# An embedding, attention and feed-forward block: TensorE's loop over batches 1 to 5 is written out

## The chip, the cores and the metric

The kernel runs on one core of a Trainium2 chip. A core has five engines that run programs of their own and meet at semaphores: TensorE (PE: matrix products and transposes, results in PSUM), VectorE (DVE), ScalarE (ACT), GpSimd (POOL) and SyncE (SP, which here only starts transfers). Sixteen DMA engines move data between HBM and the core's memory (SBUF). The metric is the device time of one execution, in microseconds.

## What is computed

Eight images and eight texts give 8 sequences of 708 tokens with 128 channels. Each goes through attention with relative positions and a feed-forward part on a low band:

```
h = patches(x) @ w.T + b                              # 196 image tokens
h = concatenate([h, take(table, x_txt)], axis=1)      # + 512 text tokens = 708
# attention on layernorm(h), 8 heads of 16 channels
content = einsum('bhnd,bhmd->bhnm', q + u_bias, k)
pos_score = relative_shift(einsum('bhnd,mhd->bhnm', q + v_bias, p))
attn = softmax((pos_score + content) * scale, axis=-1)
h = h + (attn @ v) @ Wproj + bproj
# feed-forward on layernorm(h)
ll, lh, hl, hh = haar_dwt2(layernorm(h))
ll_new = gelu(interp(ll) @ fc1_w.T + fc1_b) @ fc2_w.T + fc2_b
h = h + haar_idwt2(ll_new, lh, hl, hh)
```

All inputs and outputs are float32.

## The kernel before

The work of a batch is cut in 48 **slots** (`SLOTS_B`): 2 groups of 4 heads, 6 steps of 128 query rows (the last has 68), and the 4 heads of the group. In slot n of batch b TensorE does the following, each of it for another slot of the pipeline:

- `score_positions` (L687) for slot n + 18 (`LEAD`): the position scores of a head's 128 rows against all 708 positions, 2 matmuls into `ps_pos`. ScalarE copies them to `raw` (L917) and starts, every second slot, a store to a buffer in HBM, `scratch_raw` (L926).
- `score_keys` (L699) for slot n: the content scores, 2 matmuls into `ps_key`. By then SyncE has loaded the stored position scores again with the relative shift in the addresses, one tile `s_shifted` for each step of 4 slots (L373, 3 buffers in a ring). VectorE adds the two and takes the row's maximum (L1162), then subtracts it (L1166).
- `turn` (L711) for slot n - 2 (`LAG`): 6 transposes of the scores into `ps_turn`; ScalarE takes the exponential (L937).
- `weigh` (L726): 4 matmuls per slot in 6 of 8 slots, the probabilities of the 8 slots before times v.

Beside it every slot may carry a side job from a table: the projections of the next batch, the output projection and the feed-forward part of the batch before, the embedding and the normalisation of the batch after the next. For the last, GpSimd loads the patches (L432) and gathers the text rows (L439) of batch b + 2 at the start of batch b, so batches 6 and 7 have none of this.

The order on each engine is the order in which the program is written; nothing plans it. Each engine runs batch 0, then a loop (`Fori`) over batches 1 to 5 whose body is one batch, then batches 6 and 7. The loop's body is written once with the batch as a register, so a wait on a count that depends on the batch needs register work ahead of it: `count` gives a number for a batch that is a number, and a register's expression in a loop. `exists` leaves out jobs of batches that there aren't; in batches 1 to 5 all of them exist. `side["emptied"]` remembers what the next user of the shared bank `ps_side` has to wait for, and is set by hand ahead of the loop's body and after it.

The steps of the prediction touch TensorE's loop (L811, in the profile the line of its branch), the first matmul of a batch (L687), SyncE's load of the shifted tile (L373) and VectorE's wait for it (L1162).

Of the kernel before, what the change touches and what calls it, by code (L numbers as in the profile page):

```python
# [40 lines left out]
BATCH = 8  # L41
# [126 lines left out]
def count(b, per, n):  # L168

    value = b * per + n  # L170
    return None if isinstance(value, int) and value <= 0 else value


def exists(b, n=0, per=1):

    return not isinstance(b, int) or 0 <= b * per + n < BATCH * per


def layer(nc, io, out):
# [3 lines left out]
    with ExitStack() as ctx:  # L183
# [6 lines left out]
        def sem(name):  # L190
            return ctx.enter_context(nc.semaphore(name))
# [111 lines left out]
        emptied = {job: sem(f"emptied_{job}") for job in SIDE}  # L303
# [24 lines left out]
        def reached(job, b, i=0):  # L328

            return count(b, SIDE[job], i + 1)  # L330
# [239 lines left out]
        def _(pe):  # L570

            side = {"emptied": None}
# [31 lines left out]
            def turn_normed(b, a):  # L604
                fill("norm_turn", b, a)
                pe.wait_ge(normed_ok, count(b, 1, 1))
                for i in range(3):
                    last = pe.transpose(three(TP)[:, i, :], normed[:, 3 * a + i, :], ident[0:TP, 0:TP])
                last.then_inc(filled["norm_turn"], 1)
# [68 lines left out]
            def score_positions(b, n, bank=ps_pos, before=0):  # L678

                g, t, hh = n // SLOTS_U % UNITS, n // GROUP % STEPS, n % GROUP  # L680
                if t in (0, STEPS // 2) and hh == 0:
                    pe.wait_ge(q_in[g][t // (STEPS // 2)], count(b, 16 * SLOTS, 16 * SLOTS * (n // SLOTS_B + 1)))
                if (used := count(b, SLOTS_B, n - before)) is not None:
                    pe.wait_ge(pos_read, used)
                rows = rows_of(t)
                for a in range(2):
                    last = pe.matmul(bank[0:rows, a, 0:HALF], q_pack[g][:, hh, t * ROWS:t * ROWS + rows],  # L687
                                     pos_pack[:, g * GROUP + hh, a * HALF:(a + 1) * HALF], start=True, stop=True)
                last.then_inc(pos_scored, 1)

            def score_keys(b, n):
                g, t, hh = n // SLOTS_U, n // GROUP % STEPS, n % GROUP
                if t == 0 and hh == 0:
                    pe.wait_ge(k_in[g], count(b, 16 * SLOTS, 16 * SLOTS))
                if (used := count(b, SLOTS_B, n)) is not None:
                    pe.wait_ge(summed, used)
                rows = rows_of(t)
                for a in range(2):
                    last = pe.matmul(ps_key[0:rows, a, 0:HALF], q_pack[g][0:PACKED, hh, t * ROWS:t * ROWS + rows],  # L699
                                     k_pack[g][:, hh, a * HALF:(a + 1) * HALF], start=True, stop=True)  # L700
                last.then_inc(key_scored, 1)
# [29 lines left out]
            def tail(b, n):  # L731
                if exists(b, n - LAG, SLOTS_B):
                    turn(b, n - LAG)
                j = n % THIRD - PV_FROM
                if 0 <= j < TILES and exists(b, n - THIRD, SLOTS_B):
                    weigh(b, n // THIRD - 1, j)

            def side_jobs(b, n):

                before, next_, after = exists(b - 1), exists(b + 1), exists(b + 2)  # L740
                if next_ and n in AT_PROJ:
                    project(b + 1, AT_PROJ.index(n))
                if before and n in AT_HEADS:
                    turn_heads(b - 1, AT_HEADS.index(n))
                if before and n in AT_BACK:
                    turn_back(b - 1, AT_BACK.index(n))
                if before and n in AT_OUT:
                    project_out(b - 1, AT_OUT.index(n))
                if after and n in AT_EMB:
                    embed(b + 2, AT_EMB.index(n))  # L750
                if after and n in AT_EMB_TURN:
                    turn_embedding(b + 2, AT_EMB_TURN.index(n))
                if before and n == AT_LOW:
                    turn_low(b - 1)
                if before and n in AT_FC1:
                    widen(b - 1, AT_FC1.index(n))
                if before and n in AT_FC2:
                    narrow(b - 1, AT_FC2.index(n))
                if next_ and n in AT_V:
                    project_v(b + 1, AT_V.index(n))  # L760
                if after and n in AT_NORM_TURN:
                    turn_normed(b + 2, AT_NORM_TURN.index(n))

            def batch(b):
                for n in range(SLOTS_B):
                    if exists(b, n + LEAD, SLOTS_B):
                        score_positions(b, n + LEAD)
                    score_keys(b, n)
                    tail(b, n)
                    side_jobs(b, n)  # L770
# [31 lines left out]
            for n in range(LEAD):  # L802
# [4 lines left out]
                    turn_embedding(1, n - EARLY_TURN)  # L807
                if n >= LEAD - 2:
                    turn_normed(1, n - LEAD + 2)
            batch(0)  # L810
            with pe.Fori(1, BATCH - 2) as b:  # L811
                side["emptied"] = (emptied["norm_turn"], reached("norm_turn", b + 1, 1))
                batch(b)
            side["emptied"] = (emptied["norm_turn"], reached("norm_turn", BATCH - 1, 1))
            batch(BATCH - 2)
            batch(BATCH - 1)
            last_b = BATCH - 1
            for n in range(SLOTS_B, SLOTS_B + THIRD):
                tail(last_b, n)
# [496 lines left out]
```

## Times and profile before

| | us |
|---|---|
| runs (3): median, lowest, highest | 1026.72, 1026.23, 1036.06 |
| the profiled execution, its own time | 1034.68 |
| its span, first to last instruction | 1032.8 |
| busy in the span: TensorE / VectorE / ScalarE / GpSimd | 883.7 / 718.3 / 693.3 / 271.7 |
| mean granted clock of TensorE, share of full speed | 0.913 |
| moved by DMA | 293.45 MB, mean 284 GB/s |

The granted clock has two levels, 2.4 GHz (1.0) and 1.2 GHz (0.5); a mean between them says how the stretch was shared. The first slot of batch 0 starts at 92.91 us of the span by VectorE's first L1162, and its last batch ends near 1000; in between, the eight batches follow each other without a pause in the plan. "Releaser" in a row is what ended an engine's idle time; "issue" means that the profile shows nothing that the engine waited for. A DMA share can read a little over 1, since times of packets that overlap are added.

### The profile page before, as it was taken

Reading aid. Unit: us, or ns where it says so; the run is one execution under the profiler, and the core shown is the slowest. Engines: PE = TensorE matmul, PEld = TensorE weight load, DVE = VectorE, ACT = ScalarE, POOL = GpSimd, SP = SyncE. Lnnn points to the kernel's source line nnn. Section 1 sums busy time; section 2 is a strip of 40 time slices with the busy share of each in tenths; the row PEclk is TensorE's granted clock in tenths of the full one; section 3 lists DMA queues with packets and bytes.
Section 4 is the critical chain, followed back from the end, with each engine's and each line's share of the span. In section 5 each row is a group of like instructions: output and inputs, shape, how many; then the busy total and the mean of one; then the engine's idle time right before and its main releaser. Section 6 shows DMA issues by size and latency. Waiting matters only on the chain.

```text
span 1032.8 us, 20970 instructions
## 1 busy us (share of the span) xinstructions
PE 883.7 (86%) x7026; PEld 559.0 (54%) x7026; DVE 718.3 (70%) x1390; ACT 693.3 (67%) x994; POOL 271.7 (26%) x210
## 2 busy tenths in 40 slices
PE   4356899899998999799998999799999989899854
PEld 2133455555565656465664656465665656565532
DVE  1304778779786887579785887579788886788651
ACT  2335767877875878587875878587878876675521
POOL 5444301343125221423125221433122210101012
PEclk8555989999998999899998999899999998898995
DMA  4279999999899998899898998899899998999300
GB/s 103 55 230 339 340 320 324 338 366 330 297 302 276 349 356 248 301 338 351 293 302 267 359 357 248 295 338 357 292 298 346 350 324 253 344 340 317 96 16 14
DMA packets 131973, 293.45 MB, mean 284 GB/s; under 512 B 17098, under 2 KB 37176, under 8 KB 131888
## 3 DMA queue, kind: packets, MB, share of 16 engines
q1 hardware_dynamic: 73776, 150.72, 45.5%
q10 hardware_dynamic: 49152, 130.70, 36.3%
q0 software_dynamic: 8960, 10.80, 3.9%
q8 instruction: 65, 1.06, 0.4%
q14 instruction: 20, 0.16, 0.0%
HBM read 139.91 MB, written 133.58 MB: 265 GB/s over the span
## 4 chain that ended last, share of the span: by engine, by line
PE 57%; DVE 11%; DMA 10%; issue 8%; ACT 7%; POOL 3%; SPq 2%; ACTq 0%; DVEq 0%; POOLq 0%
PE ps_turn L711 17%; PE ps_out L726 11%; PE ps_key L699 10%; PE ps_pos L687 9%; DMA s_shifted<-scratch_raw 7%; DVE s_shifted L1162 6%; PE ps_side L616 2%; PE ps_side L663 2%; ACT s_raw L917 2%; SPq L339 2%; POOL s_h L439 2%; DMA s_h<-table,s_index 1%; PE ps_side L673 1%; ACT s_probs_t L937 1%; DVE s_shifted L1166 1%
## 5 line engine op out<-in xcount | busy, mean ns | idle before, releaser
L1162 DVE CUSTOM_DVE_ANT_0 s_shifted<-ps_key,s_shifted 128x708 f32<-128x708 f32 (+1 forms) x384 | 343.0, 893 | 181.6 <-PE ps_key L699 166.9
L937 ACT ACTIVATE s_probs_t<-ps_turn 118x768 f32<-118x768 f32 (+1 forms) x384 | 292.0, 760 | 115.1 <-PE ps_turn L711 106.6
L917 ACT ACTIVATE s_raw<-ps_pos 128x708 f32<-128x708 f32 (+1 forms) x375 | 285.7, 762 | 104.3 <-PE ps_pos L687 98.7
L711 PE MATMUL ps_turn<-s_ident,s_shifted 128*118 128x128 f32 (+1 forms) x2304 | 311.1, 273 | 13.5 <-ACT s_probs_t L937 10.7
L711 PEld LDWEIGHTS ps_turn<-s_ident,s_shifted 128*118 128x118 f32 (+1 forms) x2304 | 266.4, 142 | 59.8 <-issue 24.7
L1166 DVE TENSOR_SCALAR s_shifted<-s_shifted,s_top 128x708 f32<-128x708 f32 (+1 forms) x384 | 264.9, 690 | 13.7
L687 PE MATMUL ps_pos<-s_pos_pack,s_q_pack 99*128 99x354 bf16 (+1 forms) x750 | 188.6, 335 | 32.5 <-issue 21.6
L699 PE MATMUL ps_key<-s_k_pack,s_q_pack 96*128 96x354 bf16 (+1 forms) x768 | 189.6, 329 | 24.9 <-DVE s_top L1162 24.2
L726 PE MATMUL ps_out<-s_probs_t,s_v_ones 118*32 118x256 f32 (+1 forms) x2304 | 179.3, 386 | 0.6 <-ACT s_probs_t L937 0.6
L687 PEld LDWEIGHTS ps_pos<-s_pos_pack,s_q_pack 99*128 99x128 bf16 (+1 forms) x750 | 61.5, 106 | 116.1 <-issue 75.1
L699 PEld LDWEIGHTS ps_key<-s_k_pack,s_q_pack 96*128 96x128 bf16 (+1 forms) x768 | 71.7, 103 | 91.3 <-DVE s_top L1162 47.2
L439 POOL DMA_INDIRECT s_h<-table,s_index x48 | 80.7, 1682 | 37.6 <-issue 21.5
L726 PEld LDWEIGHTS ps_out<-s_probs_t,s_v_ones 118*32 118x32 f32 x2304 | 47.2, 110 | 48.9 <-issue 45.0
L489 POOL TENSOR_TENSOR s_parts<-s_scratch,s_parts 128x708 bf16<-128x708 f32 x16 | 24.6, 1535 | 88.0 <-ACT s_parts L882 88.0
L1060 DVE COPY s_h<-ps_side 33x384 f32<-33x384 f32 x8 | 4.4, 550 | 53.6 <-DMA s_h<-table,s_index 46.9
L497 POOL TENSOR_TENSOR s_normed<-s_h,s_mean 118x768 f32<-118x768 f32 x8 | 11.8, 1470 | 109.5 <-DVE s_mean L1073 109.5
L487 POOL TENSOR_TENSOR s_scratch<-s_heads,s_parts 128x708 f32<-128x708 f32 x8 | 12.2, 1529 | 101.0 <-ACT s_parts L878 101.0
L616 PE MATMUL ps_side<-s_normed_t,s_w_qkv 128*128 128x354 f32 x64 | 30.1, 555 | 4.3 <-ACT s_heads L867 2.1
L479 POOL DMA_DIRECT2D out<-s_fin_h x8 | 6.1, 762 | 105.1 <-DVE s_fin_h L1148 105.1
L487 POOL TENSOR_TENSOR s_scratch<-s_normed,s_parts 128x708 f32<-128x708 f32 x8 | 12.3, 1537 | 77.1 <-ACT s_parts L878 77.1
L506 POOL TENSOR_TENSOR s_heads<-s_fin_h,s_fin_mean 118x768 f32<-118x768 f32 x8 | 11.8, 1469 | 78.4 <-DVE s_fin_mean L1105 78.4
L588 PE MATMUL ps_side<-s_patches,s_tok_w 128*128 128x196 f32 x96 | 23.7, 393 | 9.9 <-DMA s_patches<-patches 9.9
(133 smaller groups left out, 689.1 us busy)
## 6 DMA issues: line engine op xcount, KB each, us to landing
scratch_raw<-s_raw ACTq DMA_DIRECT2D x160, 709.0 KB, 7.6
s_shifted<-scratch_raw SPq DMA_DIRECT2D x80, 1416.0 KB, 10.8
scratch_raw<-s_raw ACTq DMA_DIRECT2D x32, 443.1 KB, 7.3
s_shifted<-scratch_raw SPq DMA_DIRECT2D x16, 885.0 KB
s_k_pack<-s_parts SPq DMA_DIRECT2D x96, 88.5 KB, 7.2
s_patches<-patches POOLq DMA_DIRECT2D x8, 588.0 KB, 5.3
s_q_pack<-s_parts SPq DMA_DIRECT2D x96, 48.0 KB, 5.3
s_q_pack<-s_parts SPq DMA_DIRECT2D x96, 40.5 KB, 7.9
```

Of the source, the lines that this page charges most:

```text
L439: pool.indirect_dma_start(h[:, j, :], None, io["table"], bass.IndirectOffsetOnAxis(ap=index[:, j:j + 1], axis=0),).then_inc(gathered, 16)
L487: pool.tensor_tensor(rest, (q_x, k_x)[t], parts[t][:, 0, :], ALU.subtract).then_inc(rest_ok, 1)
L489: pool.tensor_tensor(parts[t][:, 2, :], rest, parts[t][:, 1, :], ALU.subtract).then_inc(third_part, 1)
L616: pe.matmul(ps_side[:, 0:HALF], w_qkv[:, m * CH:(m + 1) * CH], normed_t[:, a * HALF:(a + 1) * HALF], start=True, stop=True).then_inc(fille ...
L687: last = pe.matmul(bank[0:rows, a, 0:HALF], q_pack[g][:, hh, t * ROWS:t * ROWS + rows], pos_pack[:, g * GROUP + hh, a * HALF:(a + 1) * HAL ...
L699: last = pe.matmul(ps_key[0:rows, a, 0:HALF], q_pack[g][0:PACKED, hh, t * ROWS:t * ROWS + rows], k_pack[g][:, hh, a * HALF:(a + 1) * HALF] ...
L711: last = pe.transpose(tiles3(ps_turn, ROWS)[0:TP, j // 3, j % 3, 0:rows], shifted[n // GROUP % SHIFT_RING][0:rows, hh, j * TP:(j + 1) * TP ...
L726: last = pe.matmul(ps_out[hh * VW:(hh + 1) * VW, 0:cols_], v_ones[u % UNITS][:, j, hh, :], probs_t[m % 2][0:TP, hh, j, 0:cols_], start=(j ...
L917: act.activation(raw[w % RAW_RING][0:rows, hh, 1:SEQ + 1].rearrange("p (a n) -> p a n", a=2), bank[0:rows, :, 0:HALF], ACT.Copy).then_inc( ...
L937: act.activation(probs_t[m % 2][0:TP, hh, :, at:at + rows].rearrange("p (a b) n -> p a b n", a=2), tiles3(ps_turn, ROWS)[0:TP, :, :, 0:row ...
L1162: dve.tensor_tensor_reduce(out=both, in0=ps_key[0:rows, :, 0:HALF], in1=both, scale=1.0, scalar=-3.0e38, op0=ALU.add, op1=ALU.max, accum_o ...
L1166: dve.tensor_scalar(tile[0:rows, hh, :], tile[0:rows, hh, :], top[0:rows, hh:hh + 1], None, ALU.subtract).then_inc(lowered, 1)
```

## The change

TensorE's three pieces (batch 0, the loop over 1 to 5, batches 6 and 7) become one loop of Python, which is written out as eight batches of straight code. The two assignments to `side["emptied"]` go, since the helper now carries the right value from batch to batch. The other four engines keep their loops.

```diff
--- before.py
+++ after.py
@@ -807,13 +807,8 @@
                     turn_embedding(1, n - EARLY_TURN)
                 if n >= LEAD - 2:
                     turn_normed(1, n - LEAD + 2)
-            batch(0)
-            with pe.Fori(1, BATCH - 2) as b:
-                side["emptied"] = (emptied["norm_turn"], reached("norm_turn", b + 1, 1))
+            for b in range(BATCH):
                 batch(b)
-            side["emptied"] = (emptied["norm_turn"], reached("norm_turn", BATCH - 1, 1))
-            batch(BATCH - 2)
-            batch(BATCH - 1)
             last_b = BATCH - 1
             for n in range(SLOTS_B, SLOTS_B + THIRD):
                 tail(last_b, n)
```

TensorE's program before, where batch 0 ends and the loop's body begins (the names are output<-inputs, then the shape and the count):

```order
L608 MATMUL ps_side<-s_ident,s_normed 128x118 x3
L811 UNCONDITIONAL_BRANCH
L811 ISA
L687 MATMUL ps_pos<-s_pos_pack,s_q_pack 128x354 x2
L694 ISA
L699 MATMUL ps_key<-s_k_pack,s_q_pack 128x354 x2
L707 REGISTER_ALU
L709 REGISTER_ALU
L711 MATMUL ps_turn<-s_ident,s_shifted 118x68 x6
L684 REGISTER_ALU
L687 MATMUL ps_pos<-s_pos_pack,s_q_pack 128x354 x2
```

and where the body ends:

```order
L726 MATMUL ps_out<-s_probs_t,s_v_ones 32x256 x4
L608 MATMUL ps_side<-s_ident,s_normed 128x118 x3
L811 REGISTER_ALU
L811 COMPARE_AND_BRANCH
L687 MATMUL ps_pos<-s_pos_pack,s_q_pack 128x354 x2
```

After the change, the boundary of batches 1 and 2 on the same engine:

```order
L726 MATMUL ps_out<-s_probs_t,s_v_ones 32x256 x4
L608 MATMUL ps_side<-s_ident,s_normed 128x118 x3
L687 MATMUL ps_pos<-s_pos_pack,s_q_pack 128x354 x2
L699 MATMUL ps_key<-s_k_pack,s_q_pack 128x354 x2
L711 MATMUL ps_turn<-s_ident,s_shifted 118x68 x6
L687 MATMUL ps_pos<-s_pos_pack,s_q_pack 128x354 x2
```

The matmuls are the same in the same order. The branch is gone at every boundary, and so are the register instructions between the matmuls. On the other engines nothing moves.

## Rows read from the trace of the kernel before

**Rows 1.** The page: busy time by engine, and the chain that ended last.

```profile
PE 883.7 (86%) x7026; PEld 559.0 (54%) x7026; DVE 718.3 (70%) x1390; ACT 693.3 (67%) x994; POOL 271.7 (26%) x210
...
PE 57%; DVE 11%; DMA 10%; issue 8%; ACT 7%; POOL 3%; SPq 2%; ACTq 0%; DVEq 0%; POOLq 0%
```

**Rows 2.** Waits of PE: who for whom, us in total, times, longest.

```profile
PE ps_pos L687 <- issue: 21.6, 4, 5.6
```

**Rows 3.** Loops' branches, TensorE (L811), VectorE (L1227): ns min/median/max, first and last start.

```profile
L811 PEldq COMPARE_BRANCH  x5: 83/5994/6320, 308.4 to 773.0; - x5
...
L1227 DVEq COMPARE_BRANCH  x5: 50/56/67, 309.1 to 773.7; - x5
```

**Rows 4.** Timeline, batches 1 to 2: start, us, engine, instruction [idle before <-releaser].

```profile
314.38 0.77 PE L687 MATMUL ps_pos<-s_pos_pack,s_q_pack 99*128 99x354 bf16 x2 [5.12 <-issue]
...
315.89 0.90 DVE L1162 CUSTOM_DVE_ANT_0 s_shifted<-ps_key,s_shifted 128x708 f32<-128x708 f32 x1 [6.34 <-PE ps_key L699]
```

**Rows 5.** Timeline, boundary of batches 5 and 6.

```profile
773.74 0.47 PE L687 MATMUL ps_pos<-s_pos_pack,s_q_pack 99*128 99x354 bf16 x2
```

**Rows 6.** Windows, tails: batch 1, sum of 1 to 4, then 5, 6; columns from:to us, busy, PEclk, DMA, GB/s.

```profile
300.94:315.89 14.95, 9.25 (x84) 6.31 (x81) 5.92 (x13) 7.26 (x12) 5.75 (x7) 0.90 0.91 344
...
sum 60.89, PE 37.01 PEld 25.23 DVE 23.73 ACT 29.01 POOL 23.05; mean PE 9.25 PEld 6.31 DVE 5.93 ACT 7.25 POOL 5.76
...
765.57:774.65 9.08, 8.50 (x85) 6.10 (x82) 5.93 (x14) 6.28 (x11) 0.92 (x2) 1.00 1.03 367
875.08:883.90 8.82, 8.34 (x82) 5.54 (x78) 5.94 (x13) 6.55 (x13) 0.95 (x1) 1.00 1.02 397
```

**Rows 7.** Windows, heads of batches 0, 1, 2, 6, 7, and the sum of 2 to 5.

```profile
92.91:137.95 45.04, 39.21 (x259) 23.91 (x260) 31.84 (x60) 30.61 (x44) 14.06 (x9) 0.83 0.99 343
198.71:243.38 44.67, 41.82 (x349) 27.15 (x348) 34.98 (x70) 34.53 (x51) 17.88 (x14) 0.96 1.01 344
315.89:359.40 43.51, 43.19 (x350) 28.39 (x349) 36.16 (x70) 34.07 (x50) 15.27 (x10) 0.91 1.00 320
...
774.65:816.78 42.13, 40.41 (x350) 26.52 (x348) 35.34 (x70) 34.62 (x51) 9.23 (x8) 1.00 1.04 348
883.90:927.57 43.67, 40.79 (x340) 26.87 (x340) 35.02 (x71) 31.13 (x43) 5.46 (x5) 0.92 1.01 331
...
sum 173.57, PE 172.25 PEld 112.85 DVE 141.51 ACT 136.29 POOL 61.52; mean PE 43.06 PEld 28.21 DVE 35.38 ACT 34.07 POOL 15.38
```

**Rows 8.** Windows, middles of batches 1 and 2; slots 28 to 31 of batches 2 and 6.

```profile
243.38:300.94 57.56, 53.83 (x453) 33.90 (x451) 47.45 (x93) 44.67 (x63) 12.49 (x8) 1.00 0.92 301
359.40:416.95 57.55, 53.82 (x452) 33.88 (x450) 47.45 (x92) 44.66 (x63) 12.49 (x8) 1.00 0.93 305
376.00:385.80 9.80, 9.80 (x80) 5.63 (x79) 8.01 (x14) 7.52 (x11) 1.53 (x1) 1.00 0.99 342
833.30:843.10 9.80, 9.80 (x80) 5.63 (x79) 8.08 (x14) 7.47 (x11) 1.53 (x1) 1.00 1.02 371
```

**Rows 9.** Loads of step 3's shifted tile: batch 1 (chain, timeline), batch 2 (DMA view, median to landing).

```profile
209.71 15.50 DMA s_shifted<-scratch_raw
...
225.43 0.90 DVE L1162 CUSTOM_DVE_ANT_0 s_shifted<-ps_key,s_shifted 128x708 f32<-128x708 f32 x1 [2.26 <-DMA s_shifted<-scratch_raw]
...
s_shifted<-scratch_raw SPq DMA_DIRECT2D x1, 1416.0 KB, 11.7
```

**Rows 10.** Register instructions of L684 on TensorE's sequencer: count, ns min/median/max.

```profile
L684 PEldq ALU_OP  x235: 32/32/36, 198.0 to 771.4; - x118
```

**Rows 11.** Windows, whole batches 0, 1 and 2.

```profile
92.91:198.71 105.80, 96.26 (x758) 59.74 (x758) 79.65 (x152) 77.42 (x113) 24.53 (x17) 0.93 0.99 335
198.71:315.89 117.18, 104.90 (x879) 67.35 (x878) 88.35 (x173) 86.46 (x125) 36.11 (x29) 0.97 0.96 323
315.89:432.10 116.21, 106.27 (x880) 68.59 (x879) 89.56 (x174) 85.99 (x124) 33.53 (x25) 0.96 0.95 313
```

**Rows 12.** Waits of VectorE for the shifted tile: us in total, times, longest.

```profile
DVE s_shifted L1162 <- DMA s_shifted<-scratch_raw: 8.1, 4, 3.7
```

## The prediction, written before the result was known

> **What bounds the kernel now.** The page comes first. TensorE is the busiest engine, 883.7 us of a span of 1032.8 us [rows 1], and the chain of waits that ended last runs over PE for 57% of the span [rows 1]. So time that PE loses is mostly time of the kernel, unless something else is late as well.
>
> Next the list of what TensorE waited for. Most of its waits are short ones for VectorE. One is different: before L687, the first matmul of a batch, PE stood still four times for 21.6 us in all, and what ended it is "issue", which means no engine and no DMA [rows 2]. Line 811 is the loop. Its COMPARE_BRANCH ran five times, took 5994 ns at the median, 6320 ns at most, and 83 ns at least [rows 3]. Five times is once per batch of the loop. Four jump back, the last falls through: four long ones, one short. VectorE's loop has the same branch five times and never takes more than 67 ns [rows 3], so what is long is TensorE's jump back and not the looping itself.
>
> The timeline shows one such stop: the first matmul of batch 2 starts at 314.38 after 5.12 us of idle, and VectorE, which lives on what PE writes, starts at 315.89 after 6.34 us without work [rows 4]. At the boundary of batches 5 and 6, where the branch falls through, the same matmul has no idle time before it [rows 5].
>
> Then I cut each batch in three by the starts of VectorE's L1162 (one per slot, 48 per batch): head = slots 0 to 19, middle = slots 20 to 43, tail = slot 44 to slot 0 of the next batch. The middles of batches 1 and 2 are 57.56 and 57.55 us (those of 3 to 5 read the same within 0.02) [rows 8]: whatever happens at a boundary is forgotten within 20 slots, and each boundary can be priced alone.
>
> **The change, part by part.**
>
> 1. *The jump back goes, four times.* The tails of batches 1 to 4 end with a jump: the first takes 14.95 us, the four together 60.89. The tail of batch 5 ends with the branch that falls through: 9.08 us [rows 6]. It holds the same slots and side jobs. Written out, all five should read 9.08: saved 60.89 - 4 x 9.08 = 24.57 us. That is more than PE's idle of 21.6, since the few matmuls after the stop run at a lower clock: the granted clock is 0.90 in the first tail with a jump and 1.00 in that without [rows 6].
>
> A rule speaks against this term. The Trainium skill (Advanced Engine Details and Errata, Control Flow Timing) puts a compare-and-branch at about 108 ns; by it four of them would be worth some 0.4 us, an estimate from that page, and not 24.57. The trace agrees for the 83 ns of the branch that falls through and differs for the four that jump. The same skill (Runtime: NRT & Kernel Launch, Instruction fetch mechanics) says why that can be: prefetch is sequential, and a taken branch whose target isn't in the instruction memory's window waits for a DMA that brings it. By this rule the gain is that of the rows.
>
> 2. *The heads after a jump.* After the stop PE restarts slowly (the head of batch 2 has a clock of 0.91), but the DMA queues have caught up by then. Without the stop both go. The heads of batches 2 to 5 now take 173.57 us together, the first of them 43.51 [rows 7]. Four heads without a jump before them are in the trace: batches 0, 1, 6 and 7 took 45.04, 44.67, 42.13 and 43.67 us [rows 7]. In batch 1 the shifted tile of step 3 came late. Its load was issued at 209.71 and took 15.50 us to land, and VectorE waited 2.26 us for it at 225.43; in batch 2 the load of the same step took 11.7 us and nobody waited [rows 9]. In the heads of batches 6 and 7 nothing is gathered or loaded for a batch two further on, so they have less traffic. Batches 2 to 5 do have those loads, as batches 0 and 1 have. So I take batch 1's 44.67 for each: 4 x 44.67 = 178.68, a loss of 5.11 us against now. The bounds are the longest and the shortest of the four: a loss of 6.59, or a gain of 173.57 - 168.52 = 5.05.
>
> 3. *Register work on TensorE's sequencer.* In the loop, waits on a batch's count need registers. Those of L684 alone ran 235 times for 32 ns each, 7.5 us over five batches [rows 10]. Whether they cost anything is seen where PE never idles: slots 28 to 31 of batch 2 (with them) and of batch 6 (without) both took 9.80 us, 9.80 of it busy, 80 matmul records each [rows 8]. So PE's array hides them, and I put them at 0. The other end is all 7.5 us of them as a gain.
>
> 4. *More program.* The written-out stream is fetched as the loop's is, ahead of the engine. Batch 6 is straight code in both kernels and its tail has no stop, 8.82 us [rows 6]. Cost 0; the other end is the slow rival below.
>
> 5. *Other engines.* VectorE, ScalarE, GpSimd and SyncE issue the same instructions in the same order; only times move. What was covered by PE's stop is the end of each batch's stores and loads, which is term 2.
>
> Sum: 24.57 - 5.11 = 19.46 us. The profiled execution took 1034.68 us, so 1015.2 for it; it is 7.96 us above the median of the runs, 1026.72. Carried to the median: 1026.72 - 19.46 = 1007.3, rounded **1007.5 us**. Its own range is about 1003 to 1012.
>
> **The rivals.**
>
> *A, the heads are free of the transfers (15%).* Batches 2 to 5 start like batch 6. Gain 24.57 + 5.05 = 29.6 us, time 997.1. For it: batch 6 had no stop before it and no wait. Against: it lacks the gathers.
>
> *B, the DMA queues become the bound (14%).* A steady batch moves 313 GB/s x 116.21 us = 36.4 MB, with a DMA share of 0.95; batch 1, with no stop before it, moved 323 GB/s [rows 11]. My forecast asks for a batch of 44.67 + 57.56 + 9.08 = 111.3 us, or 327 GB/s. Batch 0 ran at 335, share 0.99, but with waits [rows 11]. If 323 is all there is, a batch takes 36.4 MB / 323 = 112.7 us, and batches 1 to 4, 466.3 us now (tails 60.89, batch 1's head 44.67, the heads of 2 to 4 some 130.5, four middles of 57.56), gain 15.5 us. If the late tile then costs 3.7 us, the longest such wait seen [rows 12], and not the 2.3 of batch 1, four heads lose 5.6 more: gain 9.9, time 1016.8. Half-way cases lie in the forecast's range.
>
> *C, the stop belongs to the profiled execution (7%).* The profiled run is 8 us over the median; if recording slows the fetch after a jump, plain runs have less to win. If they jump in 0.1 us: 1026.7, no change. For it are the 8 us; against it, a run without a profile took 1036.06 us and the four stops sum to 21.6, not 8.
>
> *D, straight code stalls too (4%), slower.* In a stretch where the queues are full, a fetch of the next piece of program comes late and PE stops for what a jump costs now, 21.6 / 4 = 5.4 us. Place: the heads, where the DMA share is about 1.0 [rows 7]. It decides from six such stops on, which cost 32 us against the 19.5 + 10.3 of gain and margin. Two per batch in batches 1 to 5: +54.0 - 19.5 = 1061.3 us. Against it: batches 0, 6 and 7 are straight code already and their heads show no such stop, and all 21.6 us of "issue" before L687 are the four jumps.
>
> That the change doesn't do what it says is excluded: in the order of the changed program no branch is left on TensorE between the batches.
>
> **How the numbers follow.** Forecast 60%, A 15%, B 14%, C 7%, D 4%. The range goes from A (997) to B (1017); it holds the forecast with term 2 at its other ends (997.1 and 1008.8) and with term 3 at its other end (999.8). 1% is 10.3 us, about what a measurement of this kernel can tell from no change, so the limit of "faster" is 1016.5. Faster: forecast, A and half of B and a bit of C, 0.84. Within 1%: the rest of B and C, 0.12. Slower: D, 0.04.
>
> **What would show it.** Term 1: no "issue" wait before L687 and five tails near 9.1 us. Term 2: heads of batches 2 to 5 near 44.7 with a wait of VectorE for the shifted tile of step 3, and a clock near 0.96 in them; A would show 42 and no wait; B heads over 46 or middles over 58. Term 3 is wrong if the middles fall below 57.5. C shows as four stops gone from the trace and the plain times unchanged. D shows as new "issue" waits inside a batch. The prediction fails if PE's stops end and some wait of a similar size stands in each head.

## The result, and the profile after

The changed kernel takes 0.9841 of the time of the one before, 95% interval 0.9815 to 0.9867. On the 1026.72 us from which the prediction was made that is 16.3 us less, 1010.4 us. The plain medians, both kernels timed again beside each other, are 1018.20 us (17 runs, 1003.67 to 1024.83) and 1029.25 us before (17 runs, 1026.23 to 1036.06). The ratio leaves out the six slowest runs of the changed kernel, those more than 1.5% above its fastest; whether they were disturbed or belong to this kernel's own scatter isn't shown, and the medians of all runs give 0.989, 11.1 us. The forecast was 1007.5 us, from 997 to 1017, against 1026.72: a plain median of 1018.20 is just past its upper end, with a median before that is 2.5 us higher. Here the changed kernel also scatters twice as much: 21 us between its ends, against 10.

The profiled execution took 1013.36 us (1034.68 before). The page's first lines, engines' busy time and the chain that ended last, answer to [rows 1]:

```profile
span 1011.4 us, 20519 instructions
PE 875.7 (87%) x7026; PEld 555.0 (55%) x7026; DVE 721.8 (71%) x1390; ACT 692.8 (68%) x994; POOL 274.3 (27%) x210
...
PE 52%; DMA 14%; DVE 12%; ACT 8%; issue 7%; POOL 3%; SPq 2%; ACTq 1%; DVEq 0%; POOLq 0%
```

There are the same 7026 matmul records in 21.4 us less span. DMA in the chain rose from 10% to 14%: with PE's stops gone, transfers end more waits. The list of waits says which (waiter, releaser, us in total, times, longest); the wait of L687 for "issue" of [rows 2] is no longer in it, and that for the shifted tile, 8.1 us in [rows 12], is now:

```profile
DVE s_shifted L1157 <- DMA s_shifted<-scratch_raw: 14.5, 7, 3.1
```

(L1157 is the L1162 of before, five lines higher.) Cut as before by the starts of this line, the tails of batches 1 to 5 (from:to us; busy time of PE, PEld, DVE, ACT, POOL; granted clock; DMA share; GB/s) answer to [rows 6]:

```profile
300.05:310.25 10.20, 8.89 (x88) 6.28 (x84) 7.51 (x13) 7.41 (x13) 3.24 (x4) 1.00 1.03 373
416.24:425.32 9.08, 8.50 (x86) 6.09 (x82) 5.93 (x13) 6.29 (x11) 0.79 (x1) 1.00 1.03 359
528.60:537.69 9.09, 8.51 (x86) 6.10 (x82) 5.94 (x14) 6.30 (x11) 1.45 (x3) 1.00 1.03 376
637.46:646.55 9.09, 8.51 (x86) 6.11 (x82) 5.94 (x14) 6.30 (x11) 1.25 (x2) 1.00 1.03 366
749.65:758.72 9.07, 8.49 (x85) 6.08 (x82) 6.10 (x13) 6.28 (x11) 1.95 (x3) 1.00 1.04 389
```

Four tails are the 9.08 of the prediction to a hundredth. In the first, 10.20 us, VectorE's subtraction in the last slot took 2.25 us in place of 0.58, while GpSimd ran at the same time:

```profile
308.08 2.25 DVE L1161 TENSOR_SCALAR s_shifted<-s_shifted,s_top 68x708 f32<-68x708 f32 x1
308.13 1.82 POOL L473 TENSOR_TENSOR s_fin_h<-s_h_now,s_b_proj 118x768 f32<-118x768 f32 x1
```

What the jumps cost can also be read from the DMA queue that the page calls "instruction", which brings program text (packets, MB, share), before and after:

```profile
q8 instruction: 65, 1.06, 0.4%
q8 instruction: 57, 0.93, 0.4%
```

Eight packets of 16 KB are gone with four jumps, two for each. The heads of batches 2 to 5, same columns, answer to [rows 7]:

```profile
310.25:356.75 46.50, 42.95 (x345) 27.70 (x344) 35.87 (x72) 33.70 (x49) 17.96 (x14) 0.93 0.99 329
425.32:468.96 43.64, 40.80 (x349) 26.32 (x348) 37.21 (x71) 34.73 (x51) 20.96 (x16) 1.00 1.04 360
537.69:579.93 42.24, 40.42 (x349) 26.37 (x348) 36.61 (x70) 34.72 (x51) 20.17 (x15) 1.00 1.04 363
646.55:692.02 45.47, 42.12 (x349) 27.39 (x348) 36.92 (x71) 34.73 (x51) 20.12 (x16) 0.96 1.00 341
sum 177.85, PE 166.29 PEld 107.79 DVE 146.61 ACT 137.87 POOL 79.22; mean PE 41.57 PEld 26.95 DVE 36.65 ACT 34.47 POOL 19.80
```

Their sum, 177.85, is near the 178.68 that was forecast, but they differ by 4 us among each other. The longest has its late tile in step 4 (slot 16), not step 3. The chain shows the load (start, us), the timeline the wait:

```profile
331.39 16.88 DMA s_shifted<-scratch_raw
```

```profile
348.49 0.90 DVE L1157 CUSTOM_DVE_ANT_0 s_shifted<-ps_key,s_shifted 128x708 f32<-128x708 f32 x1 [3.09 <-DMA s_shifted<-scratch_raw]
```

What the prediction did not have is in two middles (answering to [rows 8], where all were 57.5), and inside the first of them a stretch at half the clock. The first row is the four slots 20 to 23 ahead of it, the second the whole middle of batch 2, the third the stretch, the fourth the middle of batch 3:

```profile
356.75:364.65 7.90, 7.10 (x74) 3.99 (x73) 6.95 (x15) 6.04 (x9) 1.52 (x1) 1.00 0.94 295
...
356.75:416.24 59.49, 56.55 (x453) 35.61 (x451) 47.43 (x93) 44.86 (x63) 12.49 (x8) 0.94 0.89 286
366.40:373.20 6.80, 6.63 (x33) 4.14 (x31) 5.26 (x11) 3.30 (x5) 1.78 (x1) 0.50 1.04 356
468.96:528.60 59.64, 56.38 (x452) 35.62 (x450) 47.42 (x92) 44.85 (x63) 12.49 (x8) 0.94 0.89 292
```

For 6.8 us the granted clock is 0.50, the lower of the two levels (1.2 GHz); before, there was no such stretch in any middle of batches 1 to 5. It lies behind slots 20 to 23, in which PE worked 7.10 of 7.90 us. The same four slots of the kernel before read the same, and its clock stayed at 1.00 through the whole middle, so these slots alone don't bring it:

```profile
359.40:367.30 7.90, 7.10 (x74) 3.99 (x73) 6.96 (x15) 6.03 (x9) 1.52 (x1) 1.00 1.00 342
```

Each such stretch costs some 2 us.

### The profile page after: what moved, and what is told of

It is laid out like the page before. It is cut to its first block, busy times and chain, and to the rows that moved or that the text cites. A ratio compares the mean times of both kernels' runs of the same rounds, so it can differ in the third digit from the quotient of the medians.

```text
span 1011.4 us, 20519 instructions
## 1 busy us (share of the span) xinstructions
PE 875.7 (87%) x7026; PEld 555.0 (55%) x7026; DVE 721.8 (71%) x1390; ACT 692.8 (68%) x994; POOL 274.3 (27%) x210
## 4 chain that ended last, share of the span: by engine, by line
PE 52%; DMA 14%; DVE 12%; ACT 8%; issue 7%; POOL 3%; SPq 2%; ACTq 1%; DVEq 0%; POOLq 0%
PE ps_turn L711 15%; DMA s_shifted<-scratch_raw 11%; PE ps_out L726 10%; PE ps_key L699 9%; PE ps_pos L687 7%; DVE s_shifted L1157 7%; ACT s_raw L912 3%; PE ps_side L616 2%; PE ps_side L663 2%; DMA scratch_raw<-s_raw 2%; SPq L339 2%; POOL s_h L439 2%; DMA s_h<-table,s_index 1%; ACT s_probs_t L932 1%; PE ps_side L673 1%
## 5 line engine op out<-in xcount | busy, mean ns | idle before, releaser
L1157 DVE CUSTOM_DVE_ANT_0 s_shifted<-ps_key,s_shifted 128x708 f32<-128x708 f32 (+1 forms) x384 | 342.6, 892 | 160.0 <-PE ps_key L699 137.8
L1161 DVE TENSOR_SCALAR s_shifted<-s_shifted,s_top 128x708 f32<-128x708 f32 (+1 forms) x384 | 270.3, 704 | 13.7
L699 PE MATMUL ps_key<-s_k_pack,s_q_pack 96*128 96x354 bf16 (+1 forms) x768 | 185.9, 324 | 30.3 <-DVE s_top L1157 29.7
L687 PE MATMUL ps_pos<-s_pos_pack,s_q_pack 99*128 99x354 bf16 (+1 forms) x750 | 184.6, 329 | 15.2 <-ACT s_raw L912 15.1
L687 PEld LDWEIGHTS ps_pos<-s_pos_pack,s_q_pack 99*128 99x128 bf16 (+1 forms) x750 | 61.0, 105 | 97.7 <-issue 54.9
L726 PEld LDWEIGHTS ps_out<-s_probs_t,s_v_ones 118*32 118x32 f32 x2304 | 46.4, 109 | 48.5 <-issue 45.1
L487 POOL TENSOR_TENSOR s_scratch<-s_heads,s_parts 128x708 f32<-128x708 f32 x8 | 12.2, 1529 | 104.4 <-ACT s_parts L873 104.4
L588 PE MATMUL ps_side<-s_patches,s_tok_w 128*128 128x196 f32 x96 | 23.6, 393 | 10.0 <-DMA s_patches<-patches 10.0
L1157 DVE DVE_READ_ACCUMULATOR2_ANT s_top<- 128x1 f32 (+1 forms) x384 | 31.3, 81 | 0.0
```

Source lines behind the costliest of these rows:

```text
L588: last = pe.matmul(ps_side[:, 0:IMG], tok_w[:, c, :], patches[:, c, :], start=(c == 0), stop=(c == KP - 1))
L726: last = pe.matmul(ps_out[hh * VW:(hh + 1) * VW, 0:cols_], v_ones[u % UNITS][:, j, hh, :], probs_t[m % 2][0:TP, hh, j, 0:cols_], start=(j ...
L1157: dve.tensor_tensor_reduce(out=both, in0=ps_key[0:rows, :, 0:HALF], in1=both, scale=1.0, scalar=-3.0e38, op0=ALU.add, op1=ALU.max, accum_o ...
L1161: dve.tensor_scalar(tile[0:rows, hh, :], tile[0:rows, hh, :], top[0:rows, hh:hh + 1], None, ALU.subtract).then_inc(lowered, 1)
```

## The experiments

Theory T: TensorE's stop at a jump is paid in full and goes in full, but it was also the time in which the transfers caught up; without it the shifted tiles of the heads come late and take back a part. It has two rivals: that PE's own work or clock sets the heads (R), and that something else in the loop than the stop was paid for (W).

**The changed kernel again.**

> The changed kernel once more, as the measure for the other runs on this chip. Both theories: ratio to the kernel before 0.984, between 1010 and 1020 us. Theory T (late shifted tiles) also says that its plain runs scatter by some 10 us while those of the kernel before scatter by less, since a jump lets the transfers catch up at every boundary and so starts each batch in the same state; in its profile the five tails are again 9.1 us (one may be 10), the heads of batches 2 to 5 differ from each other by 2 to 4 us, and not in the same batches as in the first profile.

Ratio 0.9811 (0.9774 to 0.9847), median 1015.49 us, runs from 1008.14 to 1027.98. The profiled execution was 1018.83 us, and its heads of batches 2 to 5 are:

```profile
309.42:354.52 45.10, 40.80 (x349) 26.32 (x348) 36.35 (x71) 34.73 (x51) 20.34 (x15) 1.00 1.02 353
421.13:467.26 46.13, 42.03 (x349) 27.27 (x348) 36.48 (x70) 34.73 (x51) 20.19 (x16) 0.96 1.01 345
533.90:580.17 46.27, 42.02 (x349) 27.29 (x348) 36.55 (x71) 34.74 (x51) 20.24 (x15) 0.96 1.01 344
646.79:694.78 47.99, 43.48 (x349) 28.49 (x348) 36.00 (x71) 34.63 (x51) 19.37 (x15) 0.93 0.99 339
sum 185.49, PE 168.34 PEld 109.38 DVE 145.38 ACT 138.83 POOL 80.13; mean PE 42.08 PEld 27.34 DVE 36.35 ACT 34.71 POOL 20.03
```

185.49 us in place of 177.85, waits for the shifted tile 22.6 us in place of 14.5, all tails 9.08 or 9.09. So tails repeat to a hundredth (but for the 10.20) and heads don't: each had another length in the other profile. In the heads of batches 2 to 5 every late tile is that of step 4 (slot 16): three waits of 6.7 us together in the first profile, four of 14.8 us here. The plain runs scatter by 20 us, more than the 10 expected; but those of the kernel before, timed beside them, scatter by 17 us (1025.08 to 1042.13, 17 runs). So a larger scatter of the changed kernel isn't shown.

**Half of the shifted tiles' load left out.**

```diff
+                moved = moved_rows(t) if isinstance(b, int) and b == 0 else moved_rows(t) // 2
-                sp.dma_start(shifted[k % SHIFT_RING][0:moved_rows(t)], rows[t * ROWS:t * ROWS + moved_rows(t)]
+                sp.dma_start(shifted[k % SHIFT_RING][0:moved], rows[t * ROWS:t * ROWS + moved]
```

> The changed kernel, but in batches 1 to 7 each load of the shifted tile brings only the first half of its rows (the other rows keep what was in the buffer), so about a quarter of the traffic is left out. Theory T: no wait for the shifted tile after batch 0, heads of batches 1 to 6 at 42.1 or a little less, middles 57.5, tails 9.1, hence batches of 108.7: against the changed kernel's 112.1 in the mean of 1 to 5 that is 17 us less, some 997 to 1001. Rival R: if PE's clock or work set the heads, 1010 or more.

Ratio 0.9679 (0.9629 to 0.973), median 994.87 us. Its heads of batches 2 to 5 (the first and the sum), and its only wait for the shifted tile:

```profile
306.93:348.35 41.42, 40.09 (x349) 26.48 (x348) 34.76 (x70) 34.71 (x51) 17.64 (x14) 1.00 0.98 291
...
sum 167.29, PE 161.72 PEld 106.58 DVE 139.45 ACT 138.31 POOL 71.96; mean PE 40.43 PEld 26.65 DVE 34.86 ACT 34.58 POOL 17.99
```

```profile
DVE s_shifted L1158 <- DMA s_shifted<-scratch_raw: 3.6, 1, 3.6
```

The only wait left is in batch 0, whose loads are whole. Three heads are 41.4 us with clock 1.00, the fourth is 43.0 with 0.96. With a quarter of the traffic out of the way PE's work gives 41.4 and no more. So R isn't what sets the heads, and 11 to 18 us of the changed kernel's four heads (177.85 or 185.49, against 167.29) go with the traffic. Not all of that is waiting for the tile. Four heads of 41.43 would be 165.7 us; of the 12.1 and 19.8 us above it, the waits for the tile are 6.7 and 14.8. Of the other 5 us or so, 3.7 and 4.9 stand in heads whose granted clock is below 1.00 (0.93 and 0.96). The changed kernel has two and three such heads of four and this run one; what brings them isn't settled.

**The same cut in the kernel before.**

> The kernel before, with its jumps, and with half of each shifted tile's load left out in batches 1 to 7 as in the run with the changed kernel (994.9 us). Theory T: with little traffic the jumps cost all they can, 4 x (5.8 to 6.4) in the tails and 4 x 1.7 in the heads after them (PE at the low clock), 31 us, so 1022 to 1028, hardly faster than the kernel before, since there the jump already covered the late tiles; heads of 2 to 5 at 43 to 43.4, tails with a jump about 15. Rival: if the jump's stop is longer under traffic, since its fetch queues behind the transfers, the tails with a jump fall to 13 or less and the time to 1015 or less.

Ratio 0.9891 (0.9848 to 0.9935), median 1019.91 us, so below what was expected. TensorE's branches and its waits for the program:

```profile
L812 PEldq COMPARE_BRANCH  x5: 83/4559/5394, 305.1 to 765.8; - x5
```

```profile
PE ps_pos L688 <- issue: 16.4, 4, 4.7
```

The heads of 2 to 5 sum to 169.85 us and the four tails with a jump to 55.75. The stop got shorter, 16.4 us in place of 21.6 [rows 2], the branch 4.6 us at the median in place of 6.0 [rows 3]: the expectation's rival was half right. A jump under less traffic is cheaper. With the same cut, between this kernel and the changed one lie 0.9891 - 0.9679 = 2.1%, some 22 us; between the whole kernels it is 1.6 to 1.9%.

**GpSimd's loads for the batch after the next, late.** They stand at the start of a batch, where the late tiles are.

```diff
-                if after:
-                    gather(b + 2)
                 if next_:
                     split(b + 1, SPLIT_Q)
                 spread_v(b, 1)
                 if before:
                     fin_center(b - 1)
                     fin_normalize(b - 1)
+                if after:
+                    gather(b + 2)
```

> The changed kernel, with GpSimd's loads for the batch after the next (index, patches, 6 gathers) issued after fin_normalize, some 55 us into a batch, and not at its start. Theory T, that the heads' traffic makes the shifted tile late: the heads of batches 2 to 5 fall from a mean of 44.5 to 42.1 to 43 us, VectorE waits for the shifted tile less than 5 us in all (14.5 in the changed kernel), clock drops in the middles go; 5 to 10 us faster than the changed kernel, so some 1003 to 1010. Rival R, that the heads are set by the clock or by PE's own work and the waits are a symptom: no change, 1013 to 1018. Second rival: the gathers come too late where they are now, and the embedding in slots 34 to 37 waits for them: slower than the changed kernel by 10 us or more.

Ratio 0.995 (0.9919 to 0.998): slower than the changed kernel. The first of the heads of batches 2 to 5 and the sum of the four, then the middle of batch 2:

```profile
309.51:351.16 41.65, 40.24 (x349) 26.46 (x348) 35.04 (x70) 34.70 (x51) 8.76 (x7) 1.00 1.03 349
...
sum 166.84, PE 160.98 PEld 105.85 DVE 140.41 ACT 138.79 POOL 35.27; mean PE 40.25 PEld 26.46 DVE 35.10 ACT 34.70 POOL 8.82
```

```profile
351.16:413.65 62.49, 56.46 (x452) 35.50 (x450) 48.58 (x92) 44.70 (x63) 23.80 (x16) 0.95 0.93 296
```

The heads did what T says, 41.7 to 41.9 each; what they gave came back, with more, as middles of 62.5 to 63.5 us. The timeline of GpSimd and ScalarE in it says who waits:

```profile
380.35 1.64 POOL L439 DMA_INDIRECT s_h<-table,s_index  x1 [0.30 <-issue]
382.01 1.54 POOL L487 TENSOR_TENSOR s_scratch<-s_heads,s_parts 128x708 f32<-128x708 f32 x1
```

```profile
383.58 0.79 ACT L877 ACTIVATE s_parts<-s_scratch 128x708 bf16<-128x708 f32 x1 [3.85 <-POOL s_scratch L487]
```

The subtraction for the next batch's k (L487) stood behind the last gather on GpSimd's queue, ScalarE waited 3.85 us for it at slot 32, and PE then 3.3 us for ScalarE. The second rival named the right kind of loss and the wrong waiter: the embedding wasn't it.

**The same move in the kernel before.**

> The same move of GpSimd's loads, in the kernel before with its jumps. Theory T: the jump's 5 us already let the transfers catch up, so the move gains little: heads of batches 2 to 5 stay at 43.4, since they are slow by the clock after the stop; batches 0 and 1 may gain 2 us each; 1022 to 1028, ratio 0.995 to 1.0. Rival R (the traffic of the gathers costs the same in both kernels): as large a gain as in the changed kernel, 5 to 10 us.

Ratio 1.0216 (1.0167 to 1.0265), median 1049.03 us: slower than both forecasts. The middles of batches 1 to 5 are 62.8 to 63.9 us here too, a loss that this expectation had left out. What it was made for, the heads of 2 to 5, reads as follows, the sum of the four:

```profile
sum 169.90, PE 168.68 PEld 111.26 DVE 136.47 ACT 136.43 POOL 21.20; mean PE 42.17 PEld 27.82 DVE 34.12 ACT 34.11 POOL 5.30
```

The move gives 173.57 - 169.90 = 3.7 us in the four heads with jumps, and 177.85 - 166.84 = 11.0 (or 18.7 against the second profile) without. So the traffic costs three times as much, or more, once the stops are gone, as T says. The two kernels with the move lie 1.0216 - 0.995 = 2.7% apart, some 27 us (the two intervals are 0.3 and 0.5% to each side), where the two without it lie 1.6 to 1.9% apart: with the gathers away from the heads, the whole stop is gained (tails 23.6 us, heads 3.1).

**The loads taken apart.** GpSimd idles twice where nobody waits for it: after `spread_v` (9.2 us in batch 2 of the changed kernel) and between `fin_center` and `fin_normalize` (6.6 us). `gather` is taken apart into `load_index`, `gather_rows` and `load_patches` (not shown), which are put there:

```diff
-                if after:
-                    gather(b + 2)
+                if after:
+                    load_index(b + 2)
                 if next_:
                     split(b + 1, SPLIT_Q)
                 spread_v(b, 1)
+                if after:
+                    gather_rows(b + 2, range(3))
                 if before:
                     fin_center(b - 1)
+                if after:
+                    gather_rows(b + 2, range(3, TILES))
+                if before:
                     fin_normalize(b - 1)
+                if after:
+                    load_patches(b + 2)
```

> The changed kernel, with GpSimd's loads for the batch after the next taken apart and put where GpSimd idles and waits for nothing: the index at the start of the batch as now, three gathers after spread_v (+33 us), three between fin_center and fin_normalize (+41 us), the patches after fin_normalize (+53 us). Theory T: the heads of batches 2 to 5 are 41.2 to 41.9 us as with all loads late, the middles stay at 57.5 to 59 since nobody waits for GpSimd at slot 32, tails 9.1: against the changed kernel's 111 to 116 us a batch that is 108 to 110, 995 to 1005 us. Rival Q, that the same bytes cost the same time wherever they are put, as the queues are full: heads 41.7, but late shifted tiles in slots 24 to 32 instead, 1010 to 1018.

Ratio 0.9759 (0.9734 to 0.9784), median 1008.75 us: faster than the kernel before by 2.4%, and than the changed kernel by 0.5 to 0.8% (the interval touches that of the changed kernel's second measurement, 0.9774 to 0.9847); all five runs lie between 1008.36 and 1012.01. The sums of its heads and middles of batches 2 to 5:

```profile
sum 169.59, PE 161.95 PEld 105.85 DVE 143.16 ACT 138.68 POOL 58.10; mean PE 40.49 PEld 26.46 DVE 35.79 ACT 34.67 POOL 14.53
...
sum 239.48, PE 225.07 PEld 141.78 DVE 193.75 ACT 179.20 POOL 71.71; mean PE 56.27 PEld 35.45 DVE 48.44 ACT 44.80 POOL 17.93
```

The heads are 42.4 in the mean, the middles 59.9 in place of 57.5. The four middles are 9.3 us over 4 x 57.54. One late tile of 1.7 us (slot 24 of batch 3) is all that is left of Q. The rest stands with the clock: in each of the four the granted clock is 0.94, that is, one stretch at the lower level, which neither T nor Q had. The time lies between what the two forecast. The heads are T's, and what was lost is the clock's for the most part.

**The patches alone.**

> The changed kernel, with the load of the patches alone (588 KB) moved from the start of the batch to after fin_normalize; index and gathers stay at the start. If the patches are what makes the shifted tile of step 4 late: heads of 41.7, 1000 to 1007. If the gathers are (362 KB, in 512 B pieces): heads stay at 44 to 46, 1012 to 1018. Theory T as such says only that the two together make 3.5 us a head.

Ratio 0.9841 (0.9789 to 0.9892), median 1015.82 us, the heads of 2 to 5:

```profile
sum 179.49, PE 165.62 PEld 107.18 DVE 147.34 ACT 138.72 POOL 78.77; mean PE 41.40 PEld 26.80 DVE 36.83 ACT 34.68 POOL 19.69
```

44.9 in the mean, between the two profiles of the changed kernel (44.5 and 46.4), with waits for the tile in all four. So with the patches gone from the head the tile is still late; with the gathers gone too it isn't (41.7). The gathers alone, with the patches left in place, were not moved, so whether they do it by themselves isn't shown.

**A pause in place of the jump.** At the ends of batches 1 to 4 TensorE runs an empty loop.

```diff
             for b in range(BATCH):
                 batch(b)
+                if 1 <= b <= 4:
+                    with pe.Fori(0, 24):
+                        alone(pe)
```

> The changed kernel, with a pause of TensorE's sequencer at the ends of batches 1 to 4: an empty loop of 24 passes, whose short jumps take 0.21 us each and 0.25 us with the counting, so about 6 us of sequencer and 5 of idle PE, with all code still written out. Theory S, that the kernel before paid for the stop and for nothing else of its loop: tails of batches 1 to 4 at 15, heads of 2 to 5 back at 43 to 43.6 without waits for the shifted tile, middles 57.55, ratio 0.995 to 1.005. Rival W, that part of the loss was the loop's register waits: ratio 0.99 or less. Rival A, that stops simply add to the changed kernel: 1016 + 21.6 = 1038, ratio 1.01.

Ratio 1.0141 (1.0108 to 1.0175), median 1043.48 us. The passes were longer than planned, and so were the stops: 31.8 us in place of 21.6.

```profile
PE ps_pos L687 <- issue: 31.8, 4, 8.2
```

The tails with a pause sum to 71.12 us (60.89 in [rows 6]), the heads of 2 to 5 to 172.13 (173.57 in [rows 7]), with one wait for the shifted tile in them, of 1.0 us. So the stops' 10.2 us more are the tails' 10.2 us more, and the heads are those of the kernel with jumps. Two of its middles have a stretch at the lower clock and are 59.5 and 59.6 us; the others are 57.5 as before. With the longer stops taken off, the tails of this straight-line program are the loop's to 0.1 us, its middles are no shorter and its four heads 1.4 us shorter in all. W, that the register waits were paid for, would have made it faster, and falls. Rival A forecast 1016 + 31.8 = 1047 for stops of this length, and 1041 comes from T (1030.9 + 10.2); plain runs of 1041.7 to 1046.2 don't separate these two, the heads do: 43.0 in the mean and not 44.5 or 46.4.

**One jump left.**

> TensorE loops over batches 1 and 2 only, so one jump back is left, at the end of batch 1; batches 3 to 7 are written out. Theory S: one tail of about 15 us (batch 1), the head of batch 2 at 43.5 with no wait for the shifted tile, and from batch 3 on the picture of the changed kernel: tails of 9.1, heads of 42 to 47. One profile can't tell the time of this one from the changed kernel's.

1024.25 us in one run. The tails of batches 1 and 2, then the heads of batches 2 and 4:

```profile
297.94:313.20 15.26, 9.26 (x84) 6.31 (x81) 5.93 (x13) 7.26 (x12) 5.75 (x7) 0.88 0.90 333
413.83:422.91 9.08, 8.50 (x86) 6.09 (x82) 5.93 (x14) 6.29 (x11) 0.81 (x2) 1.00 1.04 367
313.20:356.29 43.09, 42.78 (x350) 28.03 (x349) 35.31 (x71) 34.09 (x50) 15.60 (x10) 0.92 0.99 324
535.36:584.22 48.86, 44.88 (x349) 29.39 (x348) 37.42 (x70) 34.73 (x51) 20.02 (x16) 0.90 0.98 328
```

The one boundary with a jump has the old tail and a head without a wait behind it, and the queue of program text moved 59 packets, two more than without a jump; batches 3 to 5 have heads of 43.67, 48.86 and 48.01. 48.86 is past the 47 that was expected.

**How far a jump may go.** Two runs.

> The changed kernel, with five loops of three passes on TensorE behind all its work, whose bodies are 16, 240, 700, 1500 and 2300 empty instructions; two jumps back in each. The queues are idle there. The time is longer by the loops' own instructions and says nothing; what is read is the branch of each loop. Theory F, that a jump waits for the program's text to be brought again: the branches of the short bodies take 50 to 100 ns each time, those of the longest about 2 us or more (less than the 6.0 us under traffic), and somewhere between lies a step. Rival: a taken branch of TensorE costs microseconds whatever the distance, as the engine has to run empty: all ten are long.

1017.06 us in one run. The bodies came out empty, so it says only this of short jumps:

```profile
L832 PEldq COMPARE_BRANCH  x15: 76/208/223, 1003.8 to 1008.8; - x15
```

Ten jumps back took about 0.21 us each, five that fall through 0.08. The rival, microseconds at any distance, falls.

> The bodies of the loops with empty instructions came out empty, so all five were short. Now the changed kernel with seven loops of three passes on TensorE behind all its work, of 8, 100, 300, 500, 700, 880 and 1200 tiny matmuls (each a weight load and a matmul, so 16 to 2400 instructions), queues idle. The time is longer by these and says nothing. Theory F, that a jump waits for program text to be brought again by DMA: the branch takes 0.21 us for short bodies and, from some length on, 1.5 to 4 us; the kernel's own loop of some 1800 instructions lies beyond the step. Rival G, that the long branch came from full DMA queues only: all stay near 0.2 us with the queues idle.

The branches of the last three loops, of 1400, 1760 and 2400 instructions (two jumps and one fall through each; the four shorter ones read as the first row):

```profile
L847 PEldq COMPARE_BRANCH  x3: 76/207/218, 1099.8 to 1134.8; - x3
L850 PEldq COMPARE_BRANCH  x3: 79/207/4509, 1158.9 to 1210.8; - x3
L853 PEldq COMPARE_BRANCH  x3: 79/3783/3793, 1245.1 to 1318.2; - x3
```

There is a step: up to 1400 instructions 0.21 us, at 1760 one jump short and one of 4.5 us, at 2400 both 3.8 us, with the DMA queues all but idle. The queue of program text shows the step too. It moved, in the two passes behind the first jump, for the body of 1400 (window 1100:1135) and for that of 2400 (1245:1318):

```profile
q8 instruction: 1, 0.02, 0.2%
q8 instruction: 22, 0.36, 2.0%
```

So the shorter body isn't brought again and the longer one is, in each pass. G, that only full queues make a jump long, falls. The kernel's own jump takes 6.0 us under its traffic and 4.6 with a quarter of it left out, so traffic adds to it.

## Why the prediction was right, and where it was not

*Term 1, the jumps: right.* Tails of 9.08, 9.09 and 9.09 us in the changed kernel (the first was 10.20 here and 9.08 in the second profile). 24.57 us were forecast, 60.89 - 37.46 = 23.4 and 60.89 - 36.34 = 24.6 came. The pause and the one jump left show that it is the stop that was paid, and with each jump go two packets of program text. By the compare-and-branch figure of the Trainium skill (Advanced Engine Details and Errata, Control Flow Timing), about 108 ns, next to nothing would have moved; the trace has 0.21 us for a short jump, and 3.8 to 6.0 us for one over the step. The Trainium skill (Runtime: NRT & Kernel Launch, Instruction fetch mechanics) says that a taken branch whose target isn't in the current window of two pages, of 256 instructions each, waits for a DMA. The DMA is borne out by the packets and by a price that grows with the traffic. The size isn't: bodies of 600, 1000 and 1400 instructions are past two pages, and their jumps took 0.21 us. The step is nearer to the 2048 instructions that the same section has for TensorE's memory, though at 1760, below that, one jump of two was long already.

*Term 2, the heads: right in its mechanism, its bound too tight.* A loss of 5.11 us was forecast, bounded at 6.59. The two profiles have 177.85 - 173.57 = 4.3 and 185.49 - 173.57 = 11.9 us, so the first profile's closeness to the forecast is in part luck. What failed is the bound: batches 0 and 1 of the kernel before were taken as the worst heads without a jump (45.04 us), but heads of 46.5 to 48.9 stand in the profiles without jumps. Batch 1 does not stand for the later ones: in the changed kernel's two profiles it took 44.84 and 44.63 us, and batches 2 to 5 between 42.24 and 47.99. The step was named wrong as well: every late tile in the heads of batches 2 to 5 is that of step 4, not step 3.

*Missing: the clock in the middles.* The prediction said that whatever happens at a boundary is forgotten within 20 slots. In both profiles of the changed kernel some middles of batches 1 to 5 are 59.4 to 59.6 us, with a stretch of 6.8 us at half the clock: 4.1 us in the first, 1.9 in the second. Why the clock falls there in some batches and not in others isn't settled. The slots are the same, and it isn't the missing jumps alone: the kernel with jumps and half the loads has it in two middles (59.72 and 59.59 us), with no late tile ahead of them.

*The sum.* 19.46 us were forecast. From slot 0 of batch 0 to slot 0 of batch 6 the first profile gains 681.74 - 666.05 = 15.7 us, the second 11.9; the ratio says 16.3 and the medians of all runs 11.1. So what the terms speak of gained 12 to 16 us, less than the forecast in both profiles. From slot 0 of batch 6 to the end, where the code was straight before, the first profile is 5.5 us shorter as well, and no run says why. That its whole gain, 21.3 us, is near the 19.46 is luck: these 5.5 us make up for the 4.1 that the middles lost.

*Terms 3, 4 and 5: right.* The middles without a clock stretch are 57.53 to 57.56 us with the register instructions and without; no "issue" wait of L687 is in the list.

*The rivals.* A (heads as batch 6) is what the run with half the loads shows, and not the kernel. B had the right direction: the transfers take back more than was forecast. C falls: the plain runs gained 11 to 16 us, where C had none. D didn't appear. The scatter of the heads was not foreseen: with the stops the heads of batches 2 to 5 were 43.0 to 43.6 us, without them 42.2 to 48.0. That the stops started each batch in nearly the same state fits this, but isn't tested.

## What to carry to other kernels

A loop's jump back is a cost of its own on the engine with the longest body: read the branch's own row, compare the boundary that jumps with the one that falls through, and write out (or shorten) the body where the row says microseconds. Before booking the gain, ask what caught up during the stop; here the heads gave back 4 to 12 of 24 us. When a load is moved away from a tight place, put it where its engine idles and check who stands behind it on that queue: moved out of the heads, the same loads gave 0.5 to 0.8% over the changed kernel when split over idle places, and cost 1.1 to 1.4% in one lump.

## What the runs showed of the hardware

- On TensorE a taken branch costs 0.21 us up to a body of 1400 instructions and 3.8 us at 2400, queues all but idle; 4.6 and 6.0 us (medians) under two levels of traffic, for the kernel's own loop. Each of the kernel's jumps brings two more packets of program text, 16 KB each.
- In a long run of tiny matmuls PE has a gap of 0.4 us after every 128 of them, that is, 256 instructions (the last run, timeline):

```profile
1218.06 3.34 PE L833 MATMUL ps_pos<-s_pos_pack 16*16 16x16 bf16 x128 [0.40 <-issue]
1221.81 3.34 PE L833 MATMUL ps_pos<-s_pos_pack 16*16 16x16 bf16 x128 [0.40 <-issue]
```

  In the changed kernel's list of PE's waits, "issue" stands only at L657, 2.2 us in 4 waits.
- Taking the 588 KB of patches away from the head left it at 44.9 us and the shifted tile late; taking the gathered rows (fewer bytes, in pieces of 512) away as well gave 41.7.
- A subtraction of VectorE took 2.25 us in place of 0.58 while GpSimd's L473 ran beside it. A tail of 9.08 us became 10.20 by it.
